# Transformer block on one core: V rotated elementwise on GpSimd, the first norm on ScalarE and VectorE, K and V kept in the second weight buffer

### What is the reference?

```python
h = layernorm(x) * (1 + ca) + sa
q, k, v = rotate(w0, h), rotate(w1, h), rotate(w2, h)   # 2x2 rotations of feature pairs
attn = softmax((2 + 2 * cin(q, k)) / scale + bias)      # cin: q.k, of the 256 features and a zero
ave = attn @ v
x = x + ga * ave / sqrt(max(|sum(ave * ave)|, 1e-8))
h = layernorm(x) * (1 + cb) + sb
# experts: top 64 tokens of 512-token groups a gate picks, of 16; plus one shared feed-forward
ffn = sum_e scatter(Wd_e @ (gelu(Wg_e @ t_e) * (Wu_e @ t_e)) * score) + shared(h)
x = x + gb * ffn
```

### What was edited?

V is no longer a matmul. The first norm is scaled on ScalarE (x times rstd minus mean times rstd), multiplied by 1+ca and shifted by sa on VectorE in row layout, and from these rows GpSimd makes V with three passes: the rows times the signed s, the rows times c, and their sum with each pair of the first reversed; a fourth pass makes V's low part. The rows c and s are made once by matmuls; the rows 1+ca and sa of a batch come by a DMA of their own. TensorE transposes the modulated rows behind the second gate_up chunk instead of ahead of it, and ScalarE copies the high part of them straight from psum. The K part, its splits and the scores are released for each half of 128 features. Scores no longer wait for V; a_times_v does. K_T and V lie in thirds of the second weight buffer, which the experts use later. The high parts of the shared hidden rows move in ScalarE's and GpSimd's orders, gate_scores and hidden move in VectorE's, the square of the softmax sum goes to GpSimd, and a one-column Gelu is run behind the softmax.

```diff
-        K_T = sb("k_t", [P, 2, KD, S], F32R)
-        V = sb("v", [P, 2, T, D], F32R)
+        K_T = W[1][:, :, 0:WCOLS].rearrange("p a (k s) -> p a k s", k=KD)
+        V = W[1][:, :, WCOLS:2 * WCOLS].rearrange("p a (t d) -> p a t d", t=T)
         ROTK = sb("rot_k", [P, 2, KD, P], F32R)
-        ROTV = sb("rot_v", [P, 2, KD, P], F32R)
+        ROT_ROWS = sb("rot_rows", [P, 2, D])
+        MOD1 = sb("mod1_rows", [P, 2, D])
+        V_ROWS = sb("v_rows", [P, T, D])
...
-        MODB = pairs_flat[:, T * S:].rearrange("p (j m d) -> p j m d", j=2, m=NMOD)
+        MODB = pairs_flat[:, T * S:].rearrange("p (j m d) -> p j m d", j=2, m=4)
         WMOD = pairs_flat[:, 0:KD * 6 * D].rearrange("p (k n) -> p k n", k=KD)
-        XN = STAGE[:, 0:T * D].rearrange("p (t d) -> p t d", t=T)
+        H1R = STAGE[:, 0:T * D].rearrange("p (t d) -> p t d", t=T)
         H2 = STAGE[:, T * D:2 * T * D].rearrange("p (t d) -> p t d", t=T)
-        H1_F = STAGE[:, 2 * T * D:].rearrange("p (k s) -> p k s", k=KD)
+        V_SWAP = STAGE[:, 2 * T * D:].rearrange("p (t d) -> p t d", t=T)
...
                 if at(i, B - 1):
 
-                    sp.wait_ge(xt_done, B)
-                    sp.wait_ge(h1_lo, B)
+                    sp.wait_ge(xt_done, KD * B)
+                    sp.wait_ge(h1r_read, B)
+                    sp.wait_ge(v_rotated, B)
                     for m in (0, 2):
                         sp.dma_start(STAGE[:, m * WCOLS:(m + 1) * WCOLS], w_exp[m][0]).then_inc(w0_in, 16)
+                if valid(i + 1) and not (isinstance(i, int) and i < 1):
+                    wait(sp, h1r_ready, i + 1)
+                    sp.dma_start(MOD1[:, :, :].rearrange("p m d -> p (m d)"),
+                                 mod_dram[bass.ds(i + 1, 1), 0:2 * D].to_broadcast((P, 2 * D))).then_inc(mod1_in, 16)
...
+                                 mod_dram[bass.ds(i, 1), 2 * D:].to_broadcast((P, 4 * D))).then_inc(mod_in[p], 16)
+                if at(i, 0):
+                    sp.wait_ge(h1r_ready, 1)
+                    sp.dma_start(MOD1[:, :, :].rearrange("p m d -> p (m d)"),
+                                 mod_dram[1:2, 0:2 * D].to_broadcast((P, 2 * D))).then_inc(mod1_in, 16)
...
+            for k in range(KD):
+                mm = pe.matmul(PC[:, 0:2 * D], CACT_T[:, k, 0:1].to_broadcast((P, P)), WMOD[:, k, 0:2 * D],
+                               start=k == 0, stop=k == KD - 1)
+            mm.then_inc(saca_ps, 1)
+            def rotation_rows():
+                pe.wait_ge(rot_cols, 1)
+                for j, cols in ((0, COS[:, 2, :]), (1, CS[:, 3, :])):
                     for k in range(KD):
-                        mm = pe.matmul(PG[:, n * B:(n + 1) * B], WMOD[:, k, j * D + m * P:j * D + (m + 1) * P],
-                                       CACT_T[:, k, :], start=k == 0, stop=k == KD - 1)
-            mm.then_inc(saca_ps, 1)
+                        mm = pe.matmul(PG[:, j * D + k * P:j * D + (k + 1) * P], cols[:, k:k + 1].to_broadcast((P, P)),
+                                       IDENT, start=True, stop=True)
+                mm.then_inc(rot_rows_ps, 1)
...
+                for k in range(KD):
+                    mm = pe.matmul(PG[0:B, 512:1024], CACT_T[:, k, :], WMOD[:, k, 0:2 * D],
+                                   start=k == 0, stop=k == KD - 1)
                 mm.then_inc(mods_ps, 1)
...
-                wait(pe, xn_ready, n + 1)
+                wait(pe, h1r_ready, n + 1)
                 wait(pe, at_hi, n * T)
                 wait(pe, at_lo, n * T)
                 for k in range(KD):
                     for t in range(T):
-                        mm = pe.transpose(PC[:, k * S + t * P:k * S + (t + 1) * P], XN[:, t, k * P:(k + 1) * P], IDENT)
-                mm.then_inc(xt_done, 1)
-            def k_and_v(n):
+                        mm = pe.transpose(PC[:, k * S + t * P:k * S + (t + 1) * P], H1R[:, t, k * P:(k + 1) * P], IDENT)
+                    mm.then_inc(xt_done, 1)
+            def keys(n):
                 if at(n, 0):
                     pe.wait_ge(rot_ready, 1)
-                wait(pe, h1_hi, n + 1)
-                wait(pe, h1_lo, n + 1)
                 for k in range(KD):
+                    wait(pe, h1_hi, n * KD + k + 1)
+                    wait(pe, h1_lo, n * KD + k + 1)
                     mm = mm3(PC[:, (KD + k) * S:(KD + k + 1) * S], lambda a: ROTK[:, a, k, :],
                              lambda a: H1_T[:, a, k, :], True, True)
-                mm.then_inc(k_done, 1)
+                    mm.then_inc(k_done, 1)
+            def scores(n):
                 for t in range(T):
                     for k in range(KD):
-                        mm = mm3(PC[:, t * D + k * P:t * D + (k + 1) * P],
-                                 lambda a: H1_T[:, a, k, t * P:(t + 1) * P], lambda a: ROTV[:, a, k, :], True, True)
-                mm.then_inc(v_done, 1)
-            def scores(n):
-                wait(pe, k_hi, n + 1)
-                wait(pe, k_lo, n + 1)
-                wait(pe, v_hi, n + 1)
-                wait(pe, v_lo, n + 1)
-                for t in range(T):
-                    for k in range(KD):
+                        if t == 0:
+                            wait(pe, k_hi, n * KD + k + 1)
+                            wait(pe, k_lo, n * KD + k + 1)
                         mm = mm3(PC[:, t * S:(t + 1) * S], lambda a: H1_T[:, a, k, t * P:(t + 1) * P],
                                  lambda a: K_T[:, a, k, :], k == 0, k == KD - 1)
                     mm.then_inc(s_done, 1)
...
+                if half == 0:
+                    wait(pe, v_hi, n + 1)
+                    wait(pe, v_lo, n + 1)
...
-                    k_and_v(i)
+                    keys(i)
...
+                if valid(i - 1):
+                    gate_up(i - 1, 1)
                 if valid(i + 1):
                     x_transposes(i + 1)
                 if at(i, -1):
+                    rotation_rows()
                     modulations()
-                if valid(i - 1):
-                    gate_up(i - 1, 1)
...
-            def h1_modulate(n):
-                if at(n, 0):
-                    act.wait_ge(saca_ready, 1)
-                act.wait_ge(xt_done, n + 1)
-                wait(act, h1_hi, n)
-                wait(act, h1_lo, n)
+            def ln1_normalise(n, p):
+                act.wait_ge(nmr1, n + 1)
+                wait(act, xt_done, n * KD)
+                wait(act, h1r_read, n)
+                for t in range(T):
+                    last = act.activation(H1R[:, t, :], X[:, p, t * D:(t + 1) * D], ACT.Identity,
+                                          bias=NMR[:, t:t + 1], scale=RS[0][:, t:t + 1])
+                last.then_inc(xn_ready, 1)
+            def h1_high(n):
                 for k in range(KD):
-                    last = act.activation(H1_F[:, k, :], PC[:, k * S:(k + 1) * S], ACT.Identity,
-                                          bias=SACA[:, 0, k, bass.ds(n, 1)], scale=SACA[:, 1, k, bass.ds(n, 1)])
-                last.then_inc(h1f_ready, 1)
-            def hidden(n, fc):
+                    act.wait_ge(xt_done, n * KD + k + 1)
+                    act.copy(H1_T[:, HI, k, :], PC[:, k * S:(k + 1) * S]).then_inc(h1_hi, 1)
+            def v_high(n):
+                act.wait_ge(v_rotated, n + 1)
+                wait(act, av_done, n * T)
+                act.copy(V[:, HI, :, :], V_ROWS[:, :, :]).then_inc(v_hi, 1)
+            def gelu(n, fc):
                 act.wait_ge(gu_done, n * KF + fc + 1)
                 act.activation(GEL[:, fc % 2, :], gu_bank(n, fc)[:, 0:S], ACT.Gelu).then_inc(gelu_done, 1)
+            def hidden_high(n, fc):
                 act.wait_ge(mul_done, n * KF + fc + 1)
                 wait(act, down_done, n * 2)
                 act.copy(HID[:, HI, fc, :], HM[:, fc % 2, :]).then_inc(hid_hi, 1)
...
-                    act.wait_ge(k_done, i + 1)
-                    act.copy(K_T[:, HI, :, :].rearrange("p k s -> p (k s)"), PC[:, KD * S:]).then_inc(k_hi, 1)
-                    act.wait_ge(v_done, i + 1)
-                    act.copy(V[:, HI, :, :].rearrange("p t d -> p (t d)"), PC[:, 0:T * D]).then_inc(v_hi, 1)
+                    for k in range(KD):
+                        act.wait_ge(k_done, i * KD + k + 1)
+                        act.copy(K_T[:, HI, k, :], PC[:, (KD + k) * S:(KD + k + 1) * S]).then_inc(k_hi, 1)
+                if valid(i - 2):
+                    hidden_high(i - 2, 2)
...
-                    hidden(i - 2, 3)
+                    gelu(i - 2, 3)
+                    hidden_high(i - 2, 3)
...
                                        accum_out=Z[:, t:t + 1]).then_inc(exp_done, 1)
+                        if t == 1:
+                            v_high(i)
+                    act.activation(WARM[:, :], CONST[:, C_HALF:C_HALF + 1], ACT.Gelu)
...
-                    hidden(i - 1, 0)
+                    gelu(i - 1, 0)
+                if valid(i + 1):
+                    ln1_normalise(i + 1, 1 - p)
+                if valid(i - 1):
```

(168 more changed lines are left out.)

14 lines of the change are left out of this document (5 added, 9 removed).

### Where does the old version spend its time?

How to read it: one execution, slowest core, us unless ns; L and a number is a source line. 1 busy time by engine, 2 the same in 40 slices (tenths; PEclk the granted TensorE clock), 3 DMA queues, 4 the chain that set the end, 5 groups by cost and what they waited for, 6 DMA issues and landing times.

```text
span 2455.3 us, 40998 instructions
## 1 busy us (share of the span) xinstructions
PE 2372.7 (97%) x14388; PEld 2087.3 (85%) x14388; DVE 1569.8 (64%) x3198; ACT 1032.8 (42%) x1912; POOL 1149.7 (47%) x997
## 2 busy tenths in 40 slices
PE   6999999999998999999988999999999999999997
PEld 5788888888887888888877888888888888888886
DVE  5667767777786778788858545555555545555553
ACT  3455545445453545445443333333333333333332
POOL 0233333333332333333344666666666666666664
PEclk8999999999998999999999999999999999999999
DMA  2111111111111111111224444444344444444433
GB/s 83 44 61 60 51 51 64 48 60 51 55 63 39 52 60 60 52 53 52 69 78 90 83 86 86 86 87 82 62 86 85 86 85 88 84 61 87 84 63 43
DMA packets 78538, 167.03 MB, mean 68 GB/s; under 512 B 11776, under 2 KB 46752, under 8 KB 78400
## 3 DMA queue, kind: packets, MB, share of 16 engines
q0 software_dynamic: 49152, 67.14, 17.0%
q1 hardware_dynamic: 29248, 97.85, 11.8%
HBM read 97.71 MB, written 67.24 MB: 67 GB/s over the span
## 4 chain that ended last, share of the span: by engine, by line
PE 83%; DVE 7%; issue 5%; POOL 2%; DMA 1%; ACT 1%; SPq 0%; DVEq 0%; POOLq 0%
PE ps L354 26%; PE ps L356 26%; PE ps L355 26%; PE ps L506 2%; DVE stage L861 2%; PE ps L392 1%; DVE bn_stats L763 1%; DMA x_rows<-h_rows,step_token 1%; PE ps L425 1%; DVE x_t L758 1%; POOL rstd L1151 1%; PE ps L447 1%; DVE hidden L758 1%; POOL out L1216 1%; POOL x_rows L1169 0%
## 5 line engine op out<-in xcount | busy, mean ns | idle before, releaser
L354 PE MATMUL ps<-x_t,weights 128*128 128x512 f32 x1536 | 615.8, 401 | 8.4 <-issue 5.9
L355 PE MATMUL ps<-x_t,weights 128*128 128x512 f32 x1536 | 601.4, 392 | 0.0
L356 PE MATMUL ps<-x_t,weights 128*128 128x512 f32 x1536 | 600.6, 391 | 0.0
L1216 POOL DMA_INDIRECT out<-x_rows,step_token x256 | 417.8, 1632 | 322.1 <-DVE x_rows L1095 263.3
L354 PE MATMUL ps<-weights,hidden 128*128 128x256 f32 x1536 | 435.5, 284 | 6.3 <-POOL hidden L1155 2.7
L356 PE MATMUL ps<-weights,hidden 128*128 128x256 f32 x1536 | 435.5, 284 | 0.0
L355 PE MATMUL ps<-weights,hidden 128*128 128x256 f32 x1536 | 435.5, 284 | 0.0
L1118 DVE TENSOR_TENSOR hidden_f<-gelu,ps 128x512 f32<-128x512 f32 x256 | 175.7, 686 | 380.7 <-ACT gelu L738 332.8
L738 ACT ACTIVATE gelu<-ps 128x512 f32<-128x512 f32 x256 | 152.8, 597 | 541.8 <-PE ps L356 516.2
L1155 POOL TENSOR_TENSOR hidden<-hidden_f,hidden 128x512 fp32r<-128x512 f32 x128 | 165.4, 1292 | 407.0 <-ACT hidden L652 407.0
L354 PEld LDWEIGHTS ps<-x_t,weights 128*128 128x128 f32 x1536 | 290.2, 189 | 68.4 <-issue 8.7
(11 more groups left out here) (174 smaller groups left out, 4450.0 us busy)
## 6 DMA issues: line engine op xcount, KB each, us to landing
pairs<-mod_rows SPq DMA_DIRECT2D x36, 512.0 KB, 4.3
x_rows<-in_x SPq DMA_DIRECT2D x32, 512.0 KB, 3.5
h_rows<-stage SPq DMA_DIRECT2D x32, 512.0 KB, 2.6
out<-y_rows SPq DMA_DIRECT2D x32, 512.0 KB, 2.9
stage<-in_wg SPq DMA_DIRECT2D x16, 512.0 KB, 3.7
stage<-in_wd SPq DMA_DIRECT2D x16, 512.0 KB, 4.5
stage<-in_wu SPq DMA_DIRECT2D x16, 512.0 KB
x_rows<-h_rows,step_token POOLq DMA_INDIRECT x256
```

What stands on the lines that cost most here:

```text
L354: pe.matmul(o, lhs(HI), rhs(HI), start=start, stop=False)
L355: pe.matmul(o, lhs(HI), rhs(LO), start=False, stop=False)
L356: return pe.matmul(o, lhs(LO), rhs(HI), start=False, stop=stop)
L1216: pool.indirect_dma_start(out=out_rows, out_offset=bass.IndirectOffsetOnAxis(ap=ICUR[g][:, t:t + 1], axis=0), in_=X1[:, g % 2, t * D:(t + ...
```

### What were the times without the change?

| | before |
|---|---|
| median of 3 runs (lowest to highest) | 2449.8 us (2448.88 to 2453.46) |
| the profiled execution's time, its span | 2457.11 us, 2455.3 us |
| busy over the span: TensorE, VectorE, ScalarE, GpSimd | 97%, 64%, 42%, 47% |
| busy in 100 to 600 us: TensorE, VectorE, ScalarE, GpSimd | 494.65, 374.32, 251.80, 175.34 us |
| busy in 600 to 1100 us: the same | 485.51, 388.65, 243.40, 168.19 us |
| granted TensorE clock in these two stretches | 1.00, 0.99 |

### Faster or slower?

Change in run time: -2.2%.

The changed kernel takes 2398.97 us (median of 4, 2398.3 to 2401.02) where the kernel before took 2451.63 us beside it: ratio 0.978, 95% interval 0.9763 to 0.9796. It is 53 us faster. The forecast was 2363 us, 87 us under the 2449.8 us measured before it, in a range that reached to 2405 us.

The account below looks back on a forecast made before the run. The prediction took TensorE to bound the attention stage: 84 us of matmuls plus 12 of waits, less 5 for the start, gives 91 us less, 2359 us; with a few short new waits 2363 us, range 2342 to 2405 us.

Parts of the forecast that it names:

- the work taken from TensorE: Attention stage: removing the 24 matmuls of V's rotation saves 2.63 us a batch, 84 us over 32 batches, all on the path.
- The wait of the transposes: TensorE's transposes of normalised rows wait 0.45 us a batch for VectorE, 14 us in all; most of it expected gone.
- The reversed-pair add and the second norm: GpSimd's add before the second norm's rstd: at 2.41 us it still leaves rstd about in time for VectorE.
- The danger named: Reversed-pair add takes 7.2 us, rstd comes late: 3.5 us a batch, 112 us, about 2470 us; slower overall given 0.06.
- The start: Kernel start: some 5 us longer, for the row DMA of the first modulation and the rotation rows.
- some 10 us on an engine that is two thirds idle; they fit: GpSimd: four added passes over 1024 columns a batch, 2.41 us each by the plain add, fit in its idle time.

### Why the forecast went the right way, and why 36 us of it did not come

**The main cause of the gain is the work taken from TensorE: right, but smaller than counted.** The forecast counted V's 24 matmuls at 2.63 us a batch by their starts, 84 us in all. Put back into the changed kernel, they cost 2.36 us a batch without a round (a step) of VectorE's top-64 search and 2.33 with one, 62 us in all (2399 to 2461 us). The starts around them tell why it is less than 2.63: without V, the step from the keys to the next product takes 0.44 us, where one matmul of the keys follows the other in 0.23. The 62 us are some 14 less than 32 times 2.36: about 6 because the four batches with two rounds grow by 0.8 us only, and about 7 because the three batches ahead of the first gate_exp row (ScalarE's, once a batch) together grow by 0.3 us only.

**The wait of the transposes, right.** They waited 0.45 us a batch for VectorE's norm, and most of the 14 us was expected to go; in the changed kernel none is left behind the first hundred microseconds. With the matmuls put back, a batch without a round still takes 0.5 us less than before.

**The reversed-pair add and the second norm, right.** The danger named was an add of three times a plain one's time. Groups of GpSimd's passes, 100 to 1100 us of the changed kernel, mean ns behind the comma:
```profile
L1245 POOL TENSOR_TENSOR v_rows<-v_rows,stage 128x1024 f32<-128x1024 f32 x28 | 67.2, 2399 | 0.0
...
L1268 POOL TENSOR_TENSOR x_rows<-tmp_rows,x_rows 128x1024 f32<-128x1024 f32 x27 | 64.8, 2400 | 39.8 <-DVE tmp_rows L940 39.8
```
2399 ns for the reversed add, 2400 for a plain one, and no steady wait at the second norm.

**The start, counted at 5 us longer, is not settled.** The first gate_exp row came 3.1 us earlier (105.2 to 102.1 us), with three batches ahead of it; in the five other runs of the changed kernel it came at 102.4 to 104.1 us. As V's matmuls are worth little there, no run shows what the longer start costs.

**The step that failed: "some 10 us on an engine that is two thirds idle; they fit".** GpSimd had the time for the passes, but they were counted on GpSimd alone. Beside them a small VectorE add, with which each round turns the positions it found into indices, is held to the end of the pass: 234 ns before, 2136 ns after. Behind it in VectorE's order stands the product that TensorE needs next, and TensorE waits for such products 22 times, 32 us in all. This, the main cause of what is missing, is shown from three sides: with the two multiplying passes cut to a quarter the add is back at 235 ns and the kernel takes 2361.8 us; with the product ahead of the round the add is still held, nothing urgent stands behind it, and the kernel takes 2363.5 us; with a reduce of one input in place of the add it takes 0.17 us inside a pass, and the kernel 2368.2 us. Each gives a batch with one round 35.1 to 35.2 us where the change as it was has 36.8.

That 2363.5 us is the forecast's time is in part luck: the matmuls were worth less than counted, and the one batch in which the second group's search starts, which the forecast did not count, fell from 52.2 to 42.3 us. The same batch takes 47.2 us in the change as it was and 46.2 with the reduce, so some 5 of the 36 us between 2399 and 2363 lie in it, and most of the 5 us between the two remedies.

Batches with two rounds stay at 36.0 to 36.6 us in these three runs. There TensorE still waits at the fourth gate-and-up product, for a product that stands behind the second round's add. In the changed kernel, VectorE's add and GpSimd's subtraction:
```profile
1051.28 0.79 DVE L1028 TENSOR_SCALAR top_indices<-best_positions,consts 128x16 f32<-128x16 uint32 x1
```
```profile
1050.77 1.27 POOL L1208 TENSOR_TENSOR hidden<-hidden_f,hidden 128x512 fp32r<-128x512 f32 x1
```
They end at 1052.07 and 1052.04 us: this add is held as well, by an instruction that is not one of V's passes. With the passes cut or the product put first it still takes 0.8 us and TensorE waits 1.3 to 1.7 us; with the reduce TensorE mostly waits 0.8 us. What the rest of that wait comes from is open.

Which instruction is held the runs show for this one place: an add with a per-partition scalar (2.13 us) and an add of two SBUF inputs (2.16 us) are held, a reduce of one input (0.17 us) isn't. The Trainium skill, page "SBUF — State Buffer", section "Who interferes with whom", says that VectorE and GpSimd share one pair of SBUF ports, held for a whole instruction, that a VectorE instruction with two SBUF inputs contends with a GpSimd instruction that reads SBUF, that tensor_scalar can contend too, where its operands let it use both ports, and that tensor_reduce never does on trn2. These runs agree in all three: 2.16, 2.13 and 0.17 us.

The trace of the kernel before had the sign. VectorE's first norm and GpSimd's add for the output, in its timeline:
```profile
615.58 3.44 DVE L861 TENSOR_SCALAR stage<-x_rows,mean_var,rstd 128x256 f32<-128x256 f32 x4 [0.37 <-POOL rstd L1151]
```
```profile
615.51 2.39 POOL L1190 TENSOR_TENSOR y_rows<-y_rows,x_rows 128x1024 f32<-128x1024 f32 x1
```
The four scalings one by one, shortest, median and longest in ns:
```profile
L861 DVE TENSOR_SCALAR stage<-x_rows,mean_var,rstd x4: 403/403/2474, 615.6 to 618.6; 128x256 f32<-128x256 f32 x4
```
The first, which starts beside a pass of 2.39 us, took 2.47 us, the others 0.40 us each. It is the very norm for which the transposes waited 0.45 us a batch. The row could have priced the new passes: an add of that kind that starts beside one waits for the rest of it, here up to 2.4 us.

### To carry to other kernels

A pass added to GpSimd has a price on VectorE: list VectorE's two-input SBUF adds and tensor_scalars that will run beside it, and ask what stands behind each in VectorE's queue. Where a short held instruction stands ahead of a product that the bounding engine needs, put the product first (here 36 us) or give the short one a form that is not held, here a reduce of one SBUF input (31 us). A forecast for a loop should be made for each kind of iteration: here the kind without a round kept all of the gain the kind with one lost half of it, the kind with two all.

### What was not expected of the hardware?

A held instruction can be as short as two elements. The bias of the softmax, a tensor_scalar over two elements a partition, is held as well; VectorE's groups in 420 to 1100 us, before and after:
```profile
L921 DVE TENSOR_SCALAR exp_bias<-neg_max,scale_bias 128x2 f32<-128x2 f32 x34 | 9.8, 289 | 3.7
```
```profile
L973 DVE TENSOR_SCALAR exp_bias<-neg_max,scale_bias 128x2 f32<-128x2 f32 x37 | 31.4, 849 | 4.0
```
Of the two in a batch one is held, to the end of GpSimd's reversed-pair add:
```profile
604.41 1.42 DVE L973 TENSOR_SCALAR exp_bias<-neg_max,scale_bias 128x2 f32<-128x2 f32 x1
```
It ends at 605.83 us, the add at 603.41 + 2.39 = 605.80. It costs no time of TensorE, as nothing that TensorE needs at once stands behind it: in a batch without a round it is held like this, and TensorE is idle for 0.05 of 35.2 us.
